# First weights in pieces inside the attention tiles, layer-norm scales split off, and gate products accumulated in one PSUM bank

## The diff under test

On VectorE the preparation of the first weights is cut into pieces (`row_sums`, `row_scales`, `rank_parts`, `v_scale`, `v_square`, `v_parts`, `picks`, `magic`, `last_parts`) that are issued between the row maxima of the steps `TILES - 8` to `TILES - 3`; the rounding (`ternary`, now with its second pass on bf16) and `low_parts` (one pass and one buffer fewer) follow in the steps `TILES - 2` and `TILES - 1`. TensorE and ScalarE turn the low-rank weights one step earlier, and the gate weights, column scales and bound before the ternary weights. The layer-norm scales are computed for the first 28 tiles (`LATE`) apart from the last 4, at the end of attention and again at the end of the ternary layer; those of the last 4 tiles are computed at the beginning of the next block. In the gate stage the weights lie in a wide zeroed tile, so that a shifted window of 128 columns puts the product of each batch into rows of its own in one PSUM bank, over 32 accumulating matmuls; VectorE adds the biases from PSUM, and the copy of the context, the ScalarE bias and the DMAs are gone. The second weights are quantised at other batches, and an exponential on a small tile follows the logarithm.

```diff
 def layer_norm_scales(nc, dve, m, sqrt_turn, lo=0, hi=TILES):
-    stats, lnw, rstd, nmr = m.stats[:, lo:hi, :], m.lnw[:, :, lo:hi], m.rstd[:, lo:hi], m.nmr[:, lo:hi]
+    layer_norm_variances(nc, dve, m, sqrt_turn, lo, hi)
+    layer_norm_factors(nc, dve, m, sqrt_turn, lo, hi)
...
     c.link(nc.vector.tensor_tensor(lnw[:, 3, :], ve, vo, ALU.add))
     c.link(nc.vector.scalar_tensor_tensor(lnw[:, 4, :], lnw[:, 3, :], 1.0 / D, lnw[:, 2, :], ALU.mult, ALU.add))
+def layer_norm_factors(nc, dve, m, sqrt_turn, lo, hi):
+    lnw, rstd, nmr = m.lnw[:, :, lo:hi], m.rstd[:, lo:hi], m.nmr[:, lo:hi]
+    c = Chain(dve, m.ln_steps)
+    c.n = LN_STEPS * (sqrt_turn - 1) + LN_VAR
     dve.wait_ge(m.ln_sqrt, sqrt_turn)
     c.link(nc.vector.reciprocal(rstd, lnw[:, 5, :]))
...
+            def prepare_weights(t, n):
+                if t == TILES - 8 and n in (1, 2, 3, NM):
+                    at = (1, 2, 3, NM).index(n)
+                    wts.row_sums(weights, 0, 2 * at, 2 * at + 2)
+                if t in (TILES - 7, TILES - 6) and n == 2:
+                    wts.row_sums(weights, 1, t - (TILES - 7), t - (TILES - 7) + 1)
+                if t in (TILES - 7, TILES - 6) and n == NM:
+                    wts.row_scales(weights, t - (TILES - 7))
+                if t == TILES - 5 and n == 1:
+                    wts.rank_parts(weights)
+                if t == TILES - 5 and n == 3:
+                    wts.v_scale(weights)
+                if t == TILES - 4 and n == 1:
+                    dve.wait_ge(rot_steps, ROT_STEPS * TILES)
+                    wts.v_square(weights)
+                if t == TILES - 4 and n == 3:
+                    wts.v_parts(weights)
+                if t == TILES - 4 and n == NM:
+                    wts.picks(weights)
+                if t == TILES - 3 and n in (1, 2):
+                    wts.magic(weights, 0, 4 * n - 4, 4 * n)
+                if t == TILES - 3 and n == 3:
+                    wts.last_parts(weights)
+                if t == TILES - 3 and n == NM:
+                    wts.magic(weights, 1, 0, DC)
+                if t == TILES - 2 and n == 1:
+                    dve.wait_ge(turned_ready, TILES)
+                    dve.wait_ge(hi_ready, TILES)
+                    dve.wait_ge(lo_ready, TILES)
+                    wts.ternary(weights, 0)
+                if t == TILES - 2 and n == NM:
+                    wts.ternary(weights, 1)
+                if t == TILES - 1 and n == 1:
+                    wts.low_parts(weights)
+                if t == TILES - 1 and n == NM:
+                    dve.wait_ge(att_steps, ATT_STEPS * LATE)
+                    layer_norm_variances(nc, dve, m, 3, 0, LATE)
+                if t == TILES and n == 0:
+                    wts.hidden_bound(weights)
...
                 for n in range(NM + 1):
+                    if isinstance(t.it, int):
+                        prepare_weights(t.n, n)
                     if n == TURN_OUT and t.plus(-1).inside():
...
                         max_low(t.plus(1))
+                    if isinstance(t.it, int) and t.n == TILES and n == ADD_OUT[1]:
+                        layer_norm_factors(nc, dve, m, 3, 0, LATE)
...
-                if isinstance(t.it, int) and t.n == TILES - 3:
-                    wts.row_scales(weights, 0)
-                    wts.row_scales(weights, 1)
-                if isinstance(t.it, int) and t.n == TILES - 2:
-                    wts.small_parts(weights)
-                if isinstance(t.it, int) and t.n == TILES - 1:
-                    dve.wait_ge(turned_ready, TILES)
-                    dve.wait_ge(hi_ready, TILES)
-                    dve.wait_ge(lo_ready, TILES)
-                    dve.wait_ge(rot_steps, ROT_STEPS * TILES)
-                    wts.ternary(weights, 0)
-                    wts.ternary(weights, 1)
-                    wts.low_parts(weights)
             steps(dve, step, TILES, RB, AHEAD, 1)
-            dve.wait_ge(att_steps, ATT_STEPS * TILES)
-            layer_norm_scales(nc, dve, m, 3)
-            wts.hidden_bound(weights)
         @block.gpsimd
...
             link(nc.gpsimd.memset(wts.gw_raw[:], 0.0))
-            link(nc.gpsimd.memset(m.gate_bias[:], 0.0))
+            link(nc.gpsimd.memset(m.gates_w[:], 0.0))
...
                         exps(t, e)
-                    if isinstance(t.it, int) and t.n == TILES - 1 and e == WEIGHTS_AT:
+                    if isinstance(t.it, int) and t.n == TILES - 2 and e == LOW_AT:
                         for written in scr_written:
                             act.wait_ge(written, 16 * TH * TILES // 2)
                         wts.turns.scalar(act, 0, wts.LOW)
+                    if isinstance(t.it, int) and t.n == TILES - 1 and e == SMALL_AT:
+                        wts.turns.scalar(act, wts.LOW, wts.SMALL)
             steps(act, step, TILES, RB, AHEAD, 1)
-            wts.turns.scalar(act, wts.LOW, wts.LOW + 4)
-            layer_norm_roots(nc, act, m, 3)
-            wts.turns.scalar(act, wts.LOW + 4)
+            layer_norm_roots(nc, act, m, 3, 0, LATE)
+            wts.turns.scalar(act, wts.SMALL)
         @block.tensor
...
-                    if isinstance(t.it, int) and t.n == TILES - 1 and e == WEIGHTS_AT:
+                    if isinstance(t.it, int) and t.n == TILES - 2 and e == LOW_AT:
                         pe.wait_ge(max_done, NM * TILES)
                         wts.turns.tensor(pe, 0, wts.LOW)
+                    if isinstance(t.it, int) and t.n == TILES - 1 and e == SMALL_AT:
+                        wts.turns.tensor(pe, wts.LOW, wts.SMALL)
+                    if isinstance(t.it, int) and t.n == TILES and e == 0:
+                        wts.turns.tensor(pe, wts.SMALL, wts.FC)
             steps(pe, step, TILES, RB, AHEAD, 1)
-            wts.turns.tensor(pe, wts.LOW)
+            wts.turns.tensor(pe, wts.FC)
...
+    def row_sums(self, c, which, lo, hi):
+        nc, raw, size = self.nc, (self.fc_raw, self.pj_raw)[which], self.sizes[which]
+        if lo == 0:
+            c.eng.wait_ge(self.loaded[("fc", "pj")[which]], 16)
+        c.mark(nc.vector.tensor_reduce(size[:, 0, lo:hi], raw[:, lo:hi, :], AX.X, ALU.add, apply_absolute_value=True))
...
     def row_scales(self, c, which):
         nc, raw, size = self.nc, (self.fc_raw, self.pj_raw)[which], self.sizes[which]
-        c.eng.wait_ge(self.loaded[("fc", "pj")[which]], 16)
-        c.link(nc.vector.tensor_reduce(size[:, 0, :], raw[:], AX.X, ALU.add, apply_absolute_value=True))
+        c.sync()
         c.link(nc.vector.tensor_scalar(size[:, 1, :], size[:, 0, :], 1.0 / raw.shape[2], 1e-5, ALU.mult, ALU.max))
         self.ready["scales", which] = c.link(nc.vector.reciprocal(size[:, 2, :], size[:, 1, :]))
+    def magic(self, c, which, lo, hi):
+        nc, raw, size = self.nc, (self.fc_raw, self.pj_raw)[which], self.sizes[which]
+        for b in range(lo, hi):
+            c.mark(nc.vector.tensor_scalar(raw[:, b, :], raw[:, b, :], size[:, 2, b:b + 1], MAGIC, ALU.mult, ALU.add))
     def ternary(self, c, which):
-        nc, raw, size, tern = self.nc, (self.fc_raw, self.pj_raw)[which], self.sizes[which], self.tern[which]
-        for b in range(raw.shape[1]):
-            c.mark(nc.vector.tensor_scalar(raw[:, b, :], raw[:, b, :], size[:, 2, b:b + 1], MAGIC, ALU.mult, ALU.add))
+        nc, raw, tern = self.nc, (self.fc_raw, self.pj_raw)[which], self.tern[which]
         c.sync()
-        c.link(nc.vector.tensor_scalar(raw[:], raw[:], -MAGIC, 1.0, ALU.add, ALU.min))
-        self.ready["tern", which] = c.link(nc.vector.tensor_scalar(tern, raw[:], -1.0, None, ALU.max))
-    def small_parts(self, c):
-        nc, m, v_size, relu_size = self.nc, self.m, self.v_size, self.relu_size
-        fc_size, pj_size = self.sizes
+        c.link(nc.vector.tensor_scalar(tern, raw[:], -MAGIC, None, ALU.add))
+        self.ready["tern", which] = c.link(nc.vector.tensor_scalar(tern, tern, 1.0, -1.0, ALU.min, ALU.max))
...
+    def v_scale(self, c):
+        nc, v_size = self.nc, self.v_size
...
+    def v_square(self, c):
+        nc, v_size = self.nc, self.v_size
+        c.link(nc.vector.tensor_tensor(self.v_sq, self.v_raw[:], self.v_raw[:], ALU.mult))
+        c.mark(nc.vector.tensor_reduce(v_size[:, 2:3], self.v_sq, AX.X, ALU.add))
...
+    def v_parts(self, c):
+        nc = self.nc
         c.link(nc.vector.tensor_copy(self.v_part[:, 0, :], self.v_raw[:]))
         c.link(nc.vector.tensor_tensor(self.v_part[:, 1, :], self.v_raw[:], self.v_part[:, 0, :], ALU.subtract))
...
-        t.add((vec, ready["size"]), self.size_row[:], [(0, self.relu_size[:, 0:1].broadcast_to([P, P]), m.ident32[:])])
+        t.add((vec, ready["size"]), self.size_row, [(0, self.relu_size[:, 0:1].broadcast_to([P, P]), m.ident32[:])])
+        both = m.ident32[0:GR, 0:64].rearrange("p (w c) -> p w c", c=32)[:, :, 0:NH]
+        t.add((vec, ready["gates"]), m.gates_w[:, :, PAD:PAD + 2 * BH].rearrange("p k (w c) -> p k w c", c=BH)[:, :, :, 0:NH],
```

(152 more changed lines are left out.)

111 lines of the change are left out of this document (51 added, 60 removed).

## The program it belongs to

```python
def _L0_xattn_ref(q, k, v):                      # q = layernorm(x), k = v = ctx, 16 heads of 16
    qh, kh = _apply_rope(q...), _apply_rope(k...)
    scores = jnp.einsum('bhqd,bhkd->bhqk', qh, kh) * scale
    attn = softmax(where(causal, scores, finfo.min))
    return jnp.einsum('bhqk,bhkd->bhqd', attn, vh)
def _bitlinear(x, w_latent):
    scale = clip(mean(abs(w_latent), axis=1, keepdims=True), 1e-05, None)
    tern = clip(round(w_latent / scale), -1.0, 1.0)
    return x @ (tern * scale).T
def _L0_ffn_ref(x, fast_b, w_fc, w_proj, u, v, gate):
    h = _bitlinear(x, w_fc) + gate * (x @ v.T @ fast_b.T @ u.T)
    r = jnp.maximum(h, 0.0)
    return _bitlinear(r * r, w_proj)
def _mlstm_cell(q, k, v, igate_w, igate_b, fgate_w, fgate_b, ln_scale):
    ifg = jnp.concatenate([q, k, v], axis=-1)
    ig = (ifg @ igate_w.T + igate_b).T
    fg = (ifg @ fgate_w.T + fgate_b).T
    log_f = jax.nn.log_sigmoid(fg)
    cs = jnp.cumsum(log_f, axis=1)
    log_D = where(mask, cs[:, :, None] - cs[:, None, :], -inf) + ig[:, None, :]
    max_log_D = jnp.max(log_D, axis=-1, keepdims=True)
    ...
x = x + _L0_xattn_ref(_layernorm(x), ctx, ctx)
x = x + _L0_ffn_ref(_layernorm(x), L0_ffn_...)
x = x + _L1_xattn_ref(_layernorm(x), ctx, ctx, L1_xattn_...)      # the mLSTM cell, 8 heads
x = x + _L1_ffn_ref(_layernorm(x), L1_ffn_...)                     # int8 fake-quantised SwiGLU
```

## Baseline

| what | value |
|---|---|
| time, median of 3 runs | 1057.29 us (1056.37 to 1058.41) |
| the profiled execution | 1059.88 us, span 1058.2 us |
| busy PE / DVE / ACT / POOL | 845.7 / 809.4 / 666.3 / 383.4 us |
| mean granted TensorE clock | 0.905 |

### One profiled run, no edit

How to read it: one execution, slowest core, us unless ns; L and a number is a source line. 1 busy time by engine, 2 the same in 40 slices (tenths; PEclk the granted TensorE clock), 3 DMA queues, 4 the chain that set the end, 5 groups by cost and what they waited for, 6 DMA issues and landing times. The chain is left out here.

```text
span 1058.2 us, 19795 instructions
## 1 busy us (share of the span) xinstructions
PE 845.7 (80%) x6111; PEld 500.9 (47%) x6132; DVE 809.4 (76%) x1528; ACT 666.3 (63%) x1217; POOL 383.4 (36%) x362
## 2 busy tenths in 40 slices
PE   0489999999999985689899869489999997447766
PEld 0244555555555542246555544357766665323233
DVE  5866888888888777278778764747888888969978
ACT  4256887878787664467565365666555546368784
POOL 4455767676666110145345310153333330000000
PEclk9968999999999986699999989589898988669969
DMA  9444343434343300000000020000000000000013
GB/s 320 118 124 99 88 96 82 105 83 95 90 86 95 76 2 1 1 1 1 1 0 1 1 90 6 2 1 1 2 1 0 0 1 1 0 1 1 0 41 119
DMA packets 103493, 48.41 MB, mean 46 GB/s; under 512 B 75384, under 2 KB 98552, under 8 KB 103432
## 3 DMA queue, kind: packets, MB, share of 16 engines
q1 hardware_dynamic: 37384, 43.46, 14.0%
q10 hardware_dynamic: 66048, 4.20, 3.8%
HBM read 34.26 MB, written 12.58 MB: 44 GB/s over the span
## 5 line engine op out<-in xcount | busy, mean ns | idle before, releaser
L571 ACT ACTIVATE probs<-ps_exp,tile_scale 128x512 f32<-128x512 f32 x320 | 209.1, 681 | 82.2 <-PE ps_exp L646 76.5
L386 DVE TENSOR_REDUCE rowmax<-ps_max 128x2 f32<-128x256 f32 (+3 forms) x256 | 204.0, 817 | 49.0 <-PE ps_max L628 46.8
L627 PE MATMUL ps_max<-ks,qs 66*128 66x384 f16 (+3 forms) x512 | 131.9, 315 | 35.9 <-DMA qs<-zeros 26.6
L645 PE MATMUL ps_exp<-qs,ks 66*128 66x384 f16 (+3 forms) x512 | 139.6, 313 | 18.3 <-ACT probs L571 16.8
L1092 POOL TENSOR_TENSOR square<-relu 128x512 f32<-128x512 f32 x64 | 77.1, 1207 | 107.1 <-ACT relu L1060 101.4
L1612 ACT ACTIVATE gate_sb<-c_g,a_t 128x128 f32<-128x128 f32 x256 | 72.9, 368 | 62.2 <-PE c_g L1806 58.6
L628 PE MATMUL ps_max<-mask_qk,ident 128*128 128x128 bf16 x512 | 104.4, 228 | 0.0
L645 PEld LDWEIGHTS ps_exp<-qs,ks 66*128 66x128 f16 x512 | 51.3, 100 | 108.3 <-ACT probs L571 77.3
L646 PE MATMUL ps_exp<-mask_kq,ident 128*128 128x128 bf16 x512 | 99.4, 226 | 0.0
L659 PE MATMUL ps_out<-probs,vs 128*32 128x512 f32 (+3 forms) x1024 | 93.3, 460 | 2.6 <-issue 1.5
L1796 PE MATMUL c_s<-q_diag,c_xT 128*128 128x512 f32 x128 | 76.1, 679 | 18.3 <-DVE pair L1654 14.2
(11 more groups left out here) (351 smaller groups left out, 1918.3 us busy)
## 6 DMA issues: line engine op xcount, KB each, us to landing
scratch<-parts SPq DMA_DIRECT2D x128, 64.0 KB, 2.5
qs<-scratch SPq DMA_DIRECT2D x64, 128.0 KB
ks<-scratch SPq DMA_DIRECT2D x64, 128.0 KB
c_sb<-in_ctx SPq DMA_DIRECT2D x8, 512.0 KB, 8.8
x_sb<-in_x SPq DMA_DIRECT2D x8, 512.0 KB, 8.8
vs<-in_ctx ACTq DMA_DIRECT2D x32, 128.0 KB, 3.2
out<-x_sb SPq DMA_DIRECT2D x8, 512.0 KB, 2.9
qs<-maxparts SPq DMA_DIRECT2D x64, 4.0 KB, 1.7
```

The source lines that it names most:

```text
L386: nc.vector.tensor_reduce(rowmax[:, t.slot2, :].rearrange("p (g i) -> p g i", i=QB)[:, 2 * h:2 * h + 2, i], ps_max[n % 2][:, :, 0:P * (i + ...
L571: nc.scalar.activation(probs[:, prob_slot(t, e), :], ps_exp[e % 2][:], ACT.Exp, scale=tile_scale[:, t.slot:t.slot + 1]).then_inc(exp_done, 1)
L627: nc.tensor.matmul(o, qs[:, t.slot, g, P * i:P * (i + 1)], ks[:, t.slot, g, 0:P * (i + 1)], start=True, stop=False)
L645: nc.tensor.matmul(o, ks[:, t.slot, g, P * j:P * (j + 1)], qs[:, t.slot, g, P * j:POS], start=True, stop=False)
```

## Forecast, written ahead of the run

Attention was taken as bound by TensorE until the last maximum, then VectorE; the gate loop by TensorE. Attention 14 + 8 - 5 = 17, ternary norm scales 3, gates 4: 24 us less, 1033 us, between 1027 and 1042.

## Measured

New time over old: 0.9844, so faster.

The changed kernel took 1041.89 us (median of 4 runs, 1037.18 to 1044.17) beside 1056.85 us before (median of 4 runs, one more than stood behind the 1057.29 us above): a ratio of 0.9844, 95% interval 0.9816 to 0.9872, so 15 us less. In a later job the same code took 1042.02 us (6 runs, 1031.67 to 1045.25), ratio 0.9849 (0.9801 to 0.9897).

The account below looks back on a forecast made before the run.

Parts of the forecast that it names:

- the last exponentials: Stretch of 27.20 us after the last row maximum: ends about 8 us earlier, since exponentials no longer wait behind weights.
- the gate stage: Gates: DMA wait becomes a bias pass (2.7 us) and down-weight integers leave the chain (2.0); 4 us less after ScalarE's stores.
- the norm scales of the ternary layer: End of the ternary layer: a serial chain of about 3 us around the reciprocal mostly falls away, 3 us less.
- Moving 13 us of pieces between the maxima costs 5 us: Attention, maxima of six steps: about 13 us of VectorE pieces move there, partly into idle time, delaying TensorE 5 us.
- Of the tail 14 us go: The 18.90 us behind the last exponentials: last tile's output, square root and last transposes keep about 5, so 14 go.
- what was expected of the DMA: Behind the gate loop: the 3.40 us wait for the DMA turns into one bias pass of about 0.7 us.
- the loop: Gate loop over batches: stays bound by TensorE (16.20 of 16.20 us) with the same count of matmuls, so nothing changes.
- The earlier integers of the down weights: Gate stage, behind the loop: these integers (1.08 and 0.89 us) leave the serial chain, counted as 2.0 us.

## Looking back

### Why the prediction held, and where its terms were off

The forecast was 1033 us in a range of 1027 to 1042, 24 us less than before; the kernel took 1041.9 us, 15 us less. The direction and the main place were right. That the time lies inside the range, by 0.1 us, is luck: the same code took 1042.02 us in a second job. Three terms were sized too large (the last exponentials, the gate stage, and in part the norm scales of the ternary layer), and one part of the reasoning, where the gain in attention comes from, was wrong.

**Main cause.** The work on the first weights no longer outlasts the exponentials. VectorE's passes over them are fewer and cheaper, the last turns (transposes by TensorE that ScalarE stores) come in a better order, and most norm scales are out of the way. From the start of the last exponential to the first norm of the ternary layer it took 19.5 us before the change and takes 6.5 us after it. VectorE's last pass over the first weights ended 7.9 us after the start of the last exponential (404.3 us) before, and ends 7.5 us ahead of it (406.0 us) now. Before, then after:

```profile
409.57 2.60 DVE L885 SCALAR_TENSOR_TENSOR low_w<-low_part,low_pick,low_w 128x1024 bf16<-128x1024 bf16 x2
```

```profile
397.74 0.75 DVE L966 TENSOR_SCALAR low_w<-parts,low_pick 128x1024 bf16<-128x1024 f32 x1
```

With all first-weights work of attention put back as before and the later stages left as changed, the kernel took 1051.1 us (ratio to before 0.9954, interval 0.9923 to 0.9986); with everything changed 1042.0 us. So the changes to attention are worth about 9 of the 15 us. The other 6 lie behind attention, 3 of them in stages whose code did not change. With only the places of the pieces put back, and the cheaper passes, the new order and the split norm scales kept, it took 1036.9 us (0.9834, interval 0.9773 to 0.9895). The two intervals do not overlap: passes, order and split norm scales are enough for the gain without the places.

The tail behind the last exponential came apart in three steps: with everything put back it was 19.5 us, with the cheaper passes alone 16.2, with the new order of turns and the split norm scales as well 11.6, and with the pieces placed between the maxima 6.5. Of the last 5.1 us, 2.0 come from small turns that moved in among the exponentials and cost 2.0 there, and the rest is paid for between the maxima, as told below.

In the order step the largest item is one wait. VectorE before the hidden bound with the old order and passes, then in the changed kernel:

```profile
417.28 0.29 DVE L953 TENSOR_REDUCE relu_size<-col_scale 128x1 f32<-128x128 f32 x1 [3.19 <-ACT relu_size L766]
```

```profile
402.72 0.29 DVE L974 TENSOR_REDUCE relu_size<-col_scale 128x1 f32<-128x128 f32 x1 [0.19 <-ACT relu_size L786]
```

In the old order ScalarE stores the turned bound last, behind the square root and all ternary weights, and VectorE waits 3.19 us for it; in the new one it is turned before them. The cheaper passes are seen in the second half of the rounding. Old passes, then the new ones (both with the old places):

```profile
392.84 1.23 DVE L841 TENSOR_SCALAR fc_raw<-fc_raw 128x2048 f32<-128x2048 f32 x1
394.10 1.23 DVE L842 TENSOR_SCALAR rot<-fc_raw 128x2048 bf16<-128x2048 f32 x1
```

```profile
393.04 1.23 DVE L843 TENSOR_SCALAR rot<-fc_raw 128x2048 bf16<-128x2048 f32 x1
394.30 0.69 DVE L844 TENSOR_SCALAR rot<-rot 128x2048 bf16<-128x2048 bf16 x1
```

The pass that reads and writes bf16 takes 0.69 us where the one on 32-bit data takes 1.23.

Part of what attention gives arrives one stage later. The ternary layer runs the same code in the eight profiles with the change or parts of it, but from 13 to 26 us behind its first norm TensorE's granted clock had three values, and the length of the stage went with them: 0.74 and 187.6 to 187.8 us (all attention work put back; only its passes kept; all pieces in one block), 0.91 or 0.92 and 185.7 us (three profiles with the changed attention), 1.00 and 183.1 us (places put back; small turns later). The kernel before had 0.74, too. That stretch with everything put back, changed, and with the places put back:

```profile
432.60:445.60 13.00, 10.42 (x37) 4.70 (x38) 3.00 (x4) 6.21 (x11) 3.51 (x4) 0.74 0.00 1
```

```profile
425.50:438.50 13.00, 10.11 (x45) 5.11 (x45) 4.73 (x6) 8.26 (x15) 5.16 (x5) 0.91 0.01 1
```

```profile
424.70:437.70 13.00, 10.01 (x49) 4.71 (x50) 5.67 (x8) 9.05 (x17) 6.11 (x6) 1.00 0.00 1
```

So, beside the kernel with everything put back, the changed one gains 2.0 us in this stage, and the one with the places put back 4.6 of the 13.6 us by which its profile is shorter. That the end of attention sets this clock fits all nine profiles, but no run tested it.

**"Moving 13 us of pieces between the maxima costs 5 us": right in size, wrong in what it brings.** The forecast took the moved pieces for a main source of the gain. They are as long as was said: the passes between the maxima add up to 13.4 us. They cost what was said, too: from the statistics just before the first piece to the last maximum it took 65.6 to 66.6 us (mean 66.3) in the four profiles with the pieces there, and 62.0 us in each of the five without them, so 4.4 us. The statistics at the end of each output show where. Before the change, then after it, the steps with the first sums (first pair) and with the scaling of the first weights (second pair):

```profile
314.54 0.43 DVE L408 BATCH_NORM_STATS2 stats<-x_sb  x1 [0.73 <-POOL x_sb L505]
324.57 0.43 DVE L408 BATCH_NORM_STATS2 stats<-x_sb 128x6 f32<-128x256 f32 x1 [0.49 <-POOL x_sb L505]
...
364.31 0.43 DVE L408 BATCH_NORM_STATS2 stats<-x_sb 128x6 f32<-128x256 f32 x1 [0.49 <-POOL x_sb L505]
...
374.02 0.43 DVE L408 BATCH_NORM_STATS2 stats<-x_sb 128x6 f32<-128x256 f32 x1 [0.49 <-POOL x_sb L505]
```

```profile
314.94 0.43 DVE L423 BATCH_NORM_STATS2 stats<-x_sb  x1 [0.74 <-POOL x_sb L548]
326.03 0.43 DVE L423 BATCH_NORM_STATS2 stats<-x_sb 128x6 f32<-128x256 f32 x1 [0.49 <-POOL x_sb L548]
...
366.55 0.43 DVE L423 BATCH_NORM_STATS2 stats<-x_sb 128x6 f32<-128x256 f32 x1 [0.50 <-POOL x_sb L548]
...
378.24 0.43 DVE L423 BATCH_NORM_STATS2 stats<-x_sb 128x6 f32<-128x256 f32 x1 [0.49 <-POOL x_sb L548]
```

The first step grew from 10.03 to 11.09 us and the second from 9.71 to 11.69; the four between them grew by 0.1 to 0.4 each. But what the places give back behind the maxima is hardly more: from the last maximum to the first norm it took 38.2 us with the places put back and 31.0 to 33.9 (mean 32.5) with them, 5.7 us. The 1.3 us between cost and return are less than the 2.9 us by which that stretch differs with the clock in the same code. Put back, the kernel took 1036.9 us (interval of the ratio 0.9773 to 0.9895) against 1042.0 (0.9801 to 0.9897): no gain from the places is shown. Whether they cost something in all stays open, as the intervals overlap. Putting all pieces in one block behind the last maximum was worse, 1048.4 us (0.9895 to 0.9955), with TensorE's granted clock at 0.62 in the stretch of the last exponentials.

**"The stretch of the last exponentials ends 8 us earlier": the term that missed most.** It measured 3.3 us in one profile of the changed code (27.8 to 24.5) and 0.4 in the other (27.4). Two things were missing. First, the small turns (gate weights, column scales, bound) that used to stand behind the exponentials were moved among them; with them put behind, the exponentials ended 2.0 us earlier and the tail was 2.0 us longer. ScalarE in the changed kernel shows the group between two exponentials:

```profile
400.85 0.27 ACT L786 ACTIVATE col_scale<-ps_max 128x128 f32<-128x128 f32 x1
401.53 0.22 ACT L786 ACTIVATE gates_w<-ps_max 128x64 f32<-128x64 f32 x1 [0.41 <-PE ps_max L776]
402.16 0.38 ACT L786 ACTIVATE col_scale<-ps_max 128x256 f32<-128x256 f32 x1 [0.41 <-PE ps_max L776]
402.44 0.17 ACT L786 ACTIVATE relu_size<-ps_max 128x1 f32<-128x1 f32 x1
403.72 1.26 ACT L614 ACTIVATE probs<-ps_exp,tile_scale 128x512 f32<-128x512 f32 x2 [1.11 <-PE ps_exp L690]
```

Second, TensorE is not free there: it was busy 20.96 of 24.50 us at a granted clock of 1.00, and the same attention code took 27.4 us at 0.88 in the profile of a kernel that differed only by a GpSimd wait in the gate stage:

```profile
382.10:409.50 27.40, 24.11 (x191) 12.02 (x184) 17.90 (x37) 16.71 (x31) 2.69 (x4) 0.88 0.01 2
```

The forecast had set ScalarE's 16.56 busy us against the length and had not asked what TensorE does in it. **"Of the tail 14 us go"** was right: 13.0.

**"The norm scales of the ternary layer: 3 us less": about half of it.** From the end of its last statistics to the first norm of the gate stage it took 3.7 us before (609.4 to 613.1) and takes 0.3 us now (597.9 to 598.2). But the chain, now of 28 tiles, has not gone: it stands in front of the last two additions, where VectorE had waited only 1.65 us for TensorE. So the first of these two additions has its statistics 5.58 us behind those of the addition ahead of it instead of 3.85. Before, then after:

```profile
601.35 0.75 DVE L1133 BATCH_NORM_STATS2 stats<-x_sb 128x6 f32<-128x256 f32 x2
...
605.20 0.75 DVE L1133 BATCH_NORM_STATS2 stats<-x_sb 128x6 f32<-128x256 f32 x2
```

```profile
588.12 0.75 DVE L1217 BATCH_NORM_STATS2 stats<-x_sb 128x6 f32<-128x256 f32 x2
...
593.70 0.75 DVE L1217 BATCH_NORM_STATS2 stats<-x_sb 128x6 f32<-128x256 f32 x2
```

That leaves 3.4 - 1.7 = 1.7 us, and the three profiles of the new code that entered the stage with the clock of before took 187.6 to 187.8 us instead of 189.3, so 1.6 us less. The other 2.0 of the 3.6 us by which the stage is shorter go with the clock, as shown under "Main cause".

**"The gate stage: 4 us less": measured 1.0.** The tail of the gates gave what was expected of the DMA (from the last product to the first scan's input 4.2 us instead of 6.8), and the loop, of which the forecast said that nothing changes, takes 5.18 us a batch instead of 5.45, some 2.2 us over 8 batches. TensorE was counted busy throughout the loop before as well, and which of the dropped steps (context copy, ScalarE bias) made it shorter is not shown. The start took most of it back. The norm scales of the last four tiles now run there, beside GpSimd's copy of a selection tile, and one 128x4 sum that reads two SBUF operands stood for 3.55 us; ScalarE's next norms and TensorE stood behind it. The copy began 0.06 us before that sum and the sum ended 0.02 us after the copy. With the copy made to wait for the norm chain the sum took 0.17 us and the stage 64.4 us instead of 68.9. The Trainium skill, "SBUF — State Buffer", section "Who interferes with whom", states that a VectorE instruction with two SBUF inputs contends with a GpSimd instruction that reads SBUF, that the contention is an exclusive lock, and that the order of issue decides who blocks. The trace agrees, with the 0.06 and 0.02 us above. The whole kernel gained little by it: 1040.5 us (ratio 0.9827, interval 0.9808 to 0.9847), which its interval does not tell from the changed kernel (0.9816 to 0.9872). The earlier integers of the down weights, for which 2 us had been counted, gave about 0.4: from the last sum that VectorE writes to the tile `drop` to the end of the stage it takes 8.1 us instead of 8.5, as ScalarE's stores and turns are as long.

**Not forecast: the later stages, whose code did not change**, took 372.0 us instead of 375.2 in the profiles. The kernel in which GpSimd's copy waits has them at 375.4, with the clock of before. In their first 15 us the granted clock was 0.53 before and 0.52 with the copy waiting, and 0.67 or 0.68 in the other seven profiles, which all took 371.8 to 372.0 us. Windows of the mLSTM tiles: before, changed, and with the copy waiting:

```profile
683.00:942.70 259.70, 208.84 (x1296) 152.15 (x1298) 200.80 (x476) 146.42 (x377) 78.57 (x54) 0.84 0.00 1
```

```profile
667.10:925.30 258.20, 206.61 (x1296) 150.73 (x1298) 201.20 (x476) 146.26 (x377) 78.54 (x54) 0.86 0.00 1
```

```profile
666.10:926.00 259.90, 209.06 (x1296) 152.34 (x1298) 200.86 (x476) 146.59 (x377) 78.56 (x54) 0.84 0.00 1
```

With the int8 layer behind them the two levels differ by 3.2 to 3.4 us, TensorE's busy time by 4.7 to 4.9 us; in the int8 layer the granted clock is 0.91 on the slower level and 0.93 on the faster. What decides which one a kernel gets was not found. As all seven others have the faster one, the change may bring it about by what TensorE does in the gate stage ahead; no run tested that, and of the kernel before there is one profile only.

### What to carry to other kernels

When a block of VectorE work stands at the end of a stage, look first for what the last consumer waits for (here a tiny turn queued behind large ones), for passes that can be dropped, and for scales of which only a part is needed at once; moving the same work into a stage where the engine looks four fifths busy can cost nearly as much as it gives. Between maxima that TensorE waits for, 13 us of pieces cost 4.4 us and gave back 5.7, and no gain showed in the kernel's time. When a stage whose code is the same in two kernels differs in length, compare TensorE's granted clock at its beginning before calling the difference noise. And before a short serial chain on VectorE is moved to the start of a block, see what GpSimd does there: here one copy held the chain, and all that waited for it, for its full 3.6 us.

### What was not expected of the hardware

A VectorE sum over 4 elements a partition lasted 3.55 us instead of 0.17, for as long as a GpSimd copy that had begun 0.06 us before it. The same code differed by 13.6 us between its fastest and slowest run (1031.67 to 1045.25 us); where the profiles show it, the granted clock of TensorE differs in the stretch (0.88 and 1.00 for the 27.4 and 24.5 us of the exponentials). The ternary layer had three lengths, 183.1, 185.7 and 187.7 us, with the same code, and each went with one clock at its beginning (1.00, 0.91 and 0.74). So a difference of 5 us between two kernels could not be read from four runs of each, and the stages of the traces were needed.
